# A window-attention block with a depthwise 3x3: all taps on VectorE, norms centred by quarter-array products

### What is the reference?

```python
# layer 0, per image, windows of 8x8 tokens, 4 heads of 16, C = 64
xn  = layernorm(x)                            # over the 64 channels of a token
q, k, v = xn @ qkv_w + qkv_b                  # per window
o   = softmax(q k^T / 4 + bias) v
x1  = x + o @ proj_w + proj_b
xn2 = layernorm(x1)
ffn = gelu(xn2 @ ffn_w1 + ffn_b1) @ ffn_w2 + ffn_w2_b
y   = x1 + ffn + depthwise3x3(x1) + dw_b      # zero padding
# layer 1
lf  = tanh(bn(mean(y) @ conv_w.T))            # 9 taps for each of 8 groups
out = (sum of the 9 reflected neighbours of y by lf) * ... + y * (lamb_h + 1)
```

### What was edited?

All eight off-centre taps of both half tiles go to VectorE. The first half's taps of tile T are placed in the feed-forward of T (four between the row maxima, four behind the `add_ff`s), the second half's in the rounds of T+1. ScalarE's products and GpSimd's additions go. The norms' mean product (128x128, all ones by 1/64) and VectorE's subtraction are replaced by a product with the 64x64 centring matrix, two for each chunk, with odd chunks crossing the halves; ScalarE squares straight from PSUM. `apply1` and `apply2` multiply the uncentred `x_in` and `x1`. `STATS_AT` goes from 3 to 2, and both halves of the residual's centre tap (`centre_f`) go ahead of `take_qk(g, 2)`.

```diff
-STATS_AT = 3
+STATS_AT = 2
-PRODUCTS_AT = ((0, 1), (2,), (3,), (4,), (5, 6), (7,), (), ())
@@ gpsimd
-            def taps(t, first, end):
...
-                    pool.wait_ge(S["product"], 2 * POOL_N * t + n + 1)
-                    fr = f[:, HALF * half:HALF * half + HALF, :]
-                    tt(fr, fr, products[n % 4], add).then_inc(S["conv_pool"], 1)
             for t in range(TILES):
-                if t:
-                    taps(t - 1, 0, POOL_N)
                 if t < LAST:
                     root(t + 1)
-                if t:
-                    taps(t - 1, POOL_N, 2 * POOL_N)
-                if t < LAST:
                     pool.wait_ge(S["x1_ready"], 4 * t + 4)
                     residual_input(t + 1)
                 power(second_norm(t), "pow_ready")
@@ tensor
-            def norm_mean(kind, t, k, rhs):
-                if NORM_BEFORE[kind, t, k]:
-                    pe.wait_ge(S["ln_read"], NORM_BEFORE[kind, t, k])
-                mm(ps[:, NORM_BANK[kind, t, k], :], mean_all[:], rhs, start=True, stop=True).then_inc(S["ln_mm"], 1)
+            def norm_centre(kind, t, pair, rows_of):
+                for k in (2 * pair, 2 * pair + 1):
+                    bank_free((kind, t, k))
+                for k in (2 * pair, 2 * pair + 1):
+                    for s, h in halves():
+                        to = (upper, lower)[(s + k) % 2]
+                        last = mm(ps[to, NORM_BANK[kind, t, k], :], centre[h, 64 * s:64 * s + 64], rows_of(k)[h],
+                                  start=True, stop=True)
+                    last.then_inc(S["ln_mm"], 1)
@@ tensor, the rounds
-                        for k in (2 * i, 2 * i + 1):
-                            if T and i == 0:
-                                pe.wait_ge(S["f_ready"], 4 * T - 1 + k)
-                            norm_mean("mean1", T + 1, k, x_chunk(k))
+                            if T:
+                                pe.wait_ge(S["f_ready"], 4 * T)
+                        norm_centre("mean1", T + 1, i, x_chunk)
@@ scalar
-            def square(k, d, read):
-                act.wait_ge(S["ln_read"], read)
-                actf(sq[:, BANK * k:BANK * k + BANK], d[:, BANK * k:BANK * k + BANK], ACT.Square).then_inc(
+            def square(kind, t, k):
+                n = first_norm(t) if kind == "mean1" else second_norm(t)
+                if k == 0 and n > 1:
+                    act.wait_ge(S["var_ready"], n - 1)
+                act.wait_ge(S["ln_mm"], NORM[kind, t, k] + 1)
+                actf(sq[:, BANK * k:BANK * k + BANK], ps[:, NORM_BANK[kind, t, k], :], ACT.Square).then_inc(
                     S["squared"], 1)
-                    if more and 1 <= i <= 2:
-                        for k in (2 * i - 2, 2 * i - 1):
-                            square(k, z1_flat, NORM["mean1", g, k] + 1)
-                    if T:
-                        for n in PRODUCTS_AT[i]:
-                            product(n)
+                    if more and i < 2:
+                        for k in (2 * i, 2 * i + 1):
+                            square("mean1", g, k)
@@ vector
+                def tap(t, n):
+                    dve.wait_ge(S["f_ready"], 4 * t + n_added[0])
+                    if n or t:
+                        dve.wait_ge(S["conv_dve"], HALF_TAPS * t + n)
...
+                    r0 = HALF * (n // len(TAPS))
+                    conv_tap(TAPS[n % len(TAPS)], HALF, x1_of(t)[:, r0:r0 + HALF + 2, :],
+                             f_of(t)[:, r0:r0 + HALF, :]).then_inc(S["conv_dve"], 1)
                 for i in range(QUADS):
-                    if more and i == 0:
-                        dve.wait_ge(S["x_loaded"], 16 * T + 32)
-                        d1(g, 0)
-                        d1(g, 1)
-                    if T and i == 0:
-                        main_tap(0)
...
-                    if T and 1 + i < 2 * DVE_N:
-                        main_tap(1 + i)
+                    if T:
+                        tap(T - 1, QUADS + i)
                 residual(T, 3)
...
                 next_max(0, 0, 1)
-                d2(0)
-                d2(1)
-                d2(2)
-                d2(3)
                 next_max(0, 2)
...
                 apply2(0)
                 apply2(1)
                 next_max(2, 2, 3)
+                if more:
+                    tap(T, 0)
                 last_halves(4, 6)
                 apply2(2)
                 apply2(3)
-                next_max(3, 0, 1, 2, 3)
+                if more:
+                    tap(T, 1)
+                next_max(3, 0, 1)
+                if more:
+                    tap(T, 2)
+                next_max(3, 2, 3)
+                if more:
+                    tap(T, 3)
...
                     for k in range(NCH):
                         add_ff(k)
+                        n_added[0] += 1
+                        tap(T, 4 + k)
```

More of the change, by code:

```diff
@@ L41 @@
 HALF = WS // 2
-L0_DVE_TAPS, L0_POOL_TAPS = TAPS[:4], TAPS[4:]
-STATS_AT = 3
+HALF_TAPS = 2 * len(TAPS)
+STATS_AT = 2
 SPREAD_AT = 6
-PRODUCTS_AT = ((0, 1), (2,), (3,), (4,), (5, 6), (7,), (), ())
 RES_AT = (2, 4, 6)
@@ L72, in norm_events @@
         order += [("scale2", t, k) for k in range(NCH)]
-    number, bank, before, last = {}, {}, {}, [0, 0]
+    number, bank, read, before = {}, {}, {}, {}
+    last, count = [None, None], {"squared": 0, "ln_read": 0}
     for n, event in enumerate(order):
[L75 to L80, removed]
+        by = "squared" if event[0].startswith("mean") else "ln_read"
+        number[event], bank[event] = n, event[2] % 2
+        count[by] += 1
+        read[event] = count[by]
+        before[event], last[bank[event]] = last[bank[event]], (by, count[by])
+    return number, bank, read, before
+NORM, NORM_BANK, NORM_READ, NORM_BEFORE = norm_events()
 def first_norm(t):
@@ L120, in bass_window_block @@
         mean_all = sb("mean_all", [128, 128])
+        mean_swap = sb("mean_swap", [128, 32])
         pick_row = sb("pick_row", [128, NCH, 128], BF16)
@@ L152, in bass_window_block @@
         k2 = rows_in[:, 4096:6144].rearrange("p (w m) -> p w m", m=64)
-        mean_32 = mean_all[:, 48:80]
+        mean_32 = (mean_all[:, 48:80], mean_swap[:])
         var_t = sq[:, 0:BANK]
@@ L212, in bass_window_block @@
         f_banks = (3, 6, 7, 2)
[L213 to L217, removed]
         y_dram = nc.dram_tensor("y_scratch", [128, HROWS, IMG], F32, kind="Internal").ap()
@@ L225, in bass_window_block @@
             score_mm exp_done pv_mm o_step o_ready proj_mm xb_ready x1_ready f1_mm gelu_done f2_mm
-            f_ready conv_dve conv_pool conv_last product x1_shift f_shift f_centre y_done y_stored seam_x y_top_kept y_top_done
+            f_ready conv_dve conv_last x1_shift f_shift f_centre y_done y_stored seam_x y_top_kept y_top_done
             last_row seam_y last_tile_acc last_row_acc mean_ready lf_mm lf_act lf_dve sh_spread sh_mm const_ready
@@ L297, in _ @@
                     sp.wait_ge(S["xb_ready"], t + 2)
-                    sp.wait_ge(S["ln_read"], NORM["mean1", t + 1, NCH - 1] + 1)
+                    sp.wait_ge(S["ln_read"], NORM_READ["scale1", t + 1, NCH - 1])
                     load_x(t + 2)
@@ L468, in hi, with bank_free @@
                 return ap.bitcast(BF16)[:, 1::2]
-            def norm_mean(kind, t, k, rhs):
-                if NORM_BEFORE[kind, t, k]:
-                    pe.wait_ge(S["ln_read"], NORM_BEFORE[kind, t, k])
-                mm(ps[:, NORM_BANK[kind, t, k], :], mean_all[:], rhs, start=True, stop=True).then_inc(S["ln_mm"], 1)
+            def bank_free(event):
+                if NORM_BEFORE[event]:
+                    signal, count = NORM_BEFORE[event]
+                    pe.wait_ge(S[signal], count)
+            def norm_centre(kind, t, pair, rows_of):
[7 more added lines that the diff above has]
+                    last.then_inc(S["ln_mm"], 1)
             def norm_stats(n, q_out=0):
@@ L480, in norm_stats @@
                 for k in range(NCH):
-                    last = mm(ps[32 * k:32 * k + 32, stat_bank, :], mean_32, sq[:, BANK * k:BANK * k + BANK],
+                    last = mm(ps[32 * k:32 * k + 32, stat_bank, :], mean_32[k % 2], sq[:, BANK * k:BANK * k + BANK],
                               start=True, stop=True)
@@ L503, in project_qk @@
             def project_qk(g, k):
-                pe.wait_ge(S["ln_read"], NORM["scale1", g, max(k, 1)] + 1)
+                pe.wait_ge(S["ln_read"], NORM_READ["scale1", g, max(k, 1)])
                 if k % 2:
@@ L640, in up @@
             def up(T, k):
-                pe.wait_ge(S["ln_read"], NORM["scale2", T, k] + 1)
+                pe.wait_ge(S["ln_read"], NORM_READ["scale2", T, k])
                 for hc in range(HC):
@@ L660, in down @@
                 else:
-                    pe.wait_ge(S["ln_read"], NORM["scale2", T, k + 2] + 1)
+                    pe.wait_ge(S["ln_read"], NORM_READ["scale2", T, k + 2])
                 for hc in range(HC):
@@ L673, in _ @@
```

(105 more changed lines are left out.)

### What did one profiled run look like?

One profiled execution on the slowest core, in us unless ns is written; L12 is line 12 of the kernel. 1 busy time (PEld: TensorE's weight loads), 2 busy tenths in 40 slices (PEclk: granted clock), 3 DMA queues, 4 the chain that ended last, 5 costly groups with the idle time before them and its releaser, 6 DMA issues.

```text
span 1643.2 us, 41218 instructions; the slowest of 8 cores (1632.7 to 1643.2 us)
## 1 busy us (share of the span) xinstructions
PE 1344.0 (82%) x18106; PEld 667.4 (41%) x18106; DVE 1066.2 (65%) x1846; ACT 958.6 (58%) x1386; POOL 581.8 (35%) x271
## 2 busy tenths in 40 slices
PE   2588979898888889897989798888979897955983
PEld 1254534444353535353444444353535353422331
DVE  4355666757584857566675758584867667677852
ACT  0426656565666665665656575666666665633664
POOL 1112352525261625345252535161625435330000
PEclk9788999999998999899999999998999899976897
DMA  1000000101000000001010100000000000054896
GB/s 46 27 2 29 2 27 2 49 2 48 6 28 27 28 27 28 27 12 43 2 53 1 53 2 32 22 28 27 28 27 28 27 2 27 2 150 90 241 281 165
DMA packets 43558, 71.71 MB, mean 44 GB/s; under 512 B 4716, under 2 KB 39156, under 8 KB 39412
## 3 DMA queue, kind: packets, MB, share of 16 engines
q1 hardware_dynamic: 39692, 52.14, 11.3%
q10 hardware_dynamic: 3688, 16.93, 2.6%
HBM read 34.84 MB, written 33.62 MB: 42 GB/s over the span
## 4 chain that ended last, share of the span: by engine, by line
PE 51%; DVE 35%; issue 4%; SPq 4%; ACT 2%; DMA 1%; ACTq 1%; POOL 1%; DVEq 0%; POOLq 0%
PE ps L654 9%; PE ps L473 8%; PE ps L667 7%; DVE f L1089 5%; DVE rows_in L1089 5%; PE ps L512 4%; PE ps L573 4%; DVE den_t L1199 3%; PE ps L537 3%; DVE den_b L1201 3%; SPq L342 3%; DVE mx L1072 3%; DVE den_t L1197 3%; PE ps L522 3%; PE ps L543 2%
## 5 line engine op out<-in xcount | busy, mean ns | idle before, releaser
L381 POOL TENSOR_TENSOR rstd<-var,half_neg 128x32 f32<-128x32 f32 x32 | 174.0, 5439 | 319.2 <-DVE var L1054 319.2
L868 ACT ACTIVATE rows_in<-ps 128x512 f32<-128x512 f32 x256 | 139.0, 595 | 228.2 <-PE ps L573 227.9
L1072 DVE TENSOR_REDUCE mx<-ps 128x8 bf16<-128x512 f32 x256 | 167.1, 685 | 79.1 <-PE ps L543 78.5
L919 ACT ACTIVATE rows_in<-ps,hidden 128x512 f32<-128x512 f32 x256 | 156.8, 687 | 87.9 <-PE ps L654 87.8
L417 POOL TENSOR_TENSOR rows_in<-rows_in,z 128x1024 f32<-128x1024 f32 x32 | 87.7, 2742 | 220.1 <-ACT z L858 212.8
L793 ACT ACTIVATE rows_in<-ps,vecs,qmask 128x512 f32<-128x512 f32 x128 | 99.5, 778 | 110.1 <-PE ps L512 108.0
L654 PE MATMUL ps<-z,w 64*128 64x512 f32 x512 | 154.0, 728 | 7.3 <-DVE z L1152 7.3
L573 PE MATMUL ps<-rows_in 32*64 32x128 f32 x4096 | 155.5, 293 | 0.0
L417 POOL TENSOR_TENSOR f<-f,z 128x1024 f32<-128x1024 f32 x28 | 78.2, 2792 | 185.5 <-ACT z L858 184.4
L1089 DVE SCALAR_TENSOR_TENSOR f<-x,channels,f 128x1024 f32<-128x1024 f32 x72 | 129.9, 1816 | 0.2
L573 PEld LDWEIGHTS ps<-rows_in 32*64 32x64 f32 x4096 | 122.2, 143 | 14.7 <-issue 3.1
(11 more groups left out here) (202 smaller groups left out, 2547.7 us busy)
## 6 DMA issues: line engine op xcount, KB each, us to landing
rows_out<-in_x SPq DMA_DIRECT2D x16, 1024.0 KB, 4.6
out<-rows_out SPq DMA_DIRECT2D x56, 192.0 KB
rows_in<-y_scratch SPq DMA_DIRECT2D x10, 1024.0 KB, 9.3
y_scratch<-f ACTq DMA_DIRECT2D x8, 1024.0 KB, 4.1
y_scratch<-rows_in ACTq DMA_DIRECT2D x7, 1024.0 KB, 3.9
rows_in<-y_scratch SPq DMA_DIRECT2D x3, 896.0 KB, 12.5
rows_in<-y_scratch SPq DMA_DIRECT2D x3, 768.0 KB, 16.3
out<-rows_out SPq DMA_DIRECT2D x28, 60.0 KB
```

Source lines behind the costliest of these rows:

```text
L381: return tt(rstd[:], var[:], half_neg[:], ALU.pow).then_inc(S[signal], 1)
L868: actf(prob[:, 2 * (i % 2) + hp, :], ps[:, s_bank + hp, :], ACT.Exp).then_inc(S["exp_done"], 1)
L919: actf(hid[:, k % 2, j, :], ps[:, f_banks[j], :], ACT.Gelu, bias=b_1[:, j // 2:j // 2 + 1]).then_inc(S["gelu_done"], 1)
L1072: V.tensor_reduce(mx[:, 8 * n:8 * n + 8], ps[:, s_bank + n % 2, :].rearrange("p (w m) -> p w m", w=8), AX.X, ALU.max).then_inc(S["guard_ma ...
```

### How long did it take before?

| | before |
|---|---|
| time, median of 3 | 1642.81 us (1642.66 to 1645.63) |
| profiled execution | 1645.04 us, span 1643.2 us |
| busy, of the span | PE 1344.0 (82%), DVE 1066.2 (65%), ACT 958.6 (58%), POOL 581.8 (35%) |
| chain that ended last | PE 51%, DVE 35%, issue 4%, SPq 4%, ACT 2% |
| GpSimd additions of products (L417) | 2.4 to 2.8 us each, 120 in all |
| VectorE taps (L1089) | 72 of 1816 ns mean, 64 of 1911 ns mean |
| mean granted clock of TensorE, this core | 0.915 |

### What was predicted before the run?

The prediction took TensorE and VectorE to bound the kernel in turn, VectorE in the attention rounds. Savings of 5 + 2.5 - 1, about 6.5 to 7.5 us in 15 tiles, 100 to 115 us, gave 1530 us, range 1485 to 1585.

### Did it help?

Change in run time: -5.6%.

| | before | after |
|---|---|---|
| time, median | 1644.22 us | 1554.88 us |
| ratio, 95% interval | | 0.9437 [0.9421, 0.9454] |
| profiled execution | 1645.04 us, span 1643.2 us | 1555.97 us, span 1554.2 us |
| granted clock, by core | 0.915 to 0.925 | 0.936 to 0.947 |

The kernel is 5.6% faster: about 93 us of 1644. Runs in which one die ran at a clearly lower granted clock are left out of the ratio.

What follows compares the result with a forecast made beforehand.

Steps and rivals of the forecast that it cites:

- main mechanism: Attention rounds: VectorE is slower than TensorE while GpSimd adds; a tap takes 2.46 or 2.58 us beside an addition, 1.28 without.
- The rounds become 5 us shorter: Attention rounds: eight taps stay on VectorE, four subtractions go, GpSimd is silent but for its roots; 5 us less per tile.
- ScalarE's squares: Attention rounds: each squaring of a pair stands in ScalarE's queue ahead of the next exponentials, some 1.5 us twice.
- A pair of centring products takes 1.0 us instead of 1.91: Norms on TensorE: centred products run four at a time on quarters of the array, about 1.0 us a pair against 1.91.
- The stretch up to the second norm's variance is 2.5 us shorter: Second norm: without its subtractions the stretch shortens by about 2.5 us; the 5.4 us power and the splitting stay.
- Eight taps in the feed-forward cost 1 us of TensorE: Feed-forward: VectorE's eight taps, 9.5 us, mostly fit in idle time; delayed row maxima cost TensorE 1 us.
- The strongest other way: Feed-forward: eight taps land wholly on the chain, 143 us against 115 saved, about 1670 us; chance of slower 0.03.
- The three terms: Each of 15 tiles: 5 + 2.5 - 1, about 6.5 to 7.5 us saved, 100 to 115 us in all.
- a regained clock: Whole kernel: fewer idle gaps may give back some of the granted clock, 0.92 in a tile; no time given.
- The tail: End of the kernel, outside the 15 tiles' savings: unchanged.

### Why was the prediction right, and which terms were mis-sized?

Forecast were 1530 us, 1485 to 1585; measured 1554.9. The direction and the main mechanism held; the saving was 89 us by the medians and not the 113 of the central figure.

Below, a tile has three stages: the rounds (eight of them: scores, exponentials, values and projection, with the 3x3 of the tile before and the next tile's first norm between them), the norm (up to the second norm's rows) and the feed-forward. Means per tile are of core 3, tiles 2 to 14. A tap is one of the 3x3's multiply-and-add operations on 128x1024 values.

**The main cause.** GpSimd's additions held up VectorE's operations that ran beside them, and VectorE is on the chain in the attention rounds. Before, a tap beside an addition took mostly 2.4 to 2.8 us against 1.28 us alone, and with the copies that were caught the hold-up was 6.5 us in a tile; after, a tap takes 1276 ns. With eight additions a tile on an unused buffer put back into the changed kernel, the rounds of a tile went from 38.8 back to 45.5 us (43.8 before the change), the tile from 82.0 to 88.8, and cores at a granted clock of 0.92 to 0.93 took 1642 to 1649 us instead of 1540 to 1554. The last tile shows it without any norm in its rounds: 40.2 us before, 39.6 with the additions back, 31.7 with only the taps changed, 31.6 after the whole change. There the additions kept VectorE busy for 38.4 us instead of 28.0 with the same 54 instructions, while TensorE's granted clock was 0.99 with them and 0.95 without: the time went into VectorE's hold-up, not into the clock.

The Trainium skill, SBUF — State Buffer, section "Who interferes with whom", says that a VectorE instruction with two SBUF inputs contends with a GpSimd instruction that reads SBUF, that one in a two-port mode, which a copy can enter, contends with GpSimd, and that one with at most one SBUF input outside those modes does not. The traces agree beside the additions: taps went from 1.28 to mostly 2.4 us and more, copies from 0.29 to 1.7 to 2.4 us, but the product with one of its inputs in PSUM stayed at 0.42 us and the transposes at 0.45; in which mode the copy ran no trace shows. The same section has the pair of ports held for the whole instruction; here GpSimd's power, 5.44 us long and with inputs in SBUF, left the taps beside it at 1.27 to 1.32 us in every run, so in this case the measurement decides.

**"The rounds become 5 us shorter": right in size (43.8 to 38.8), wrong in its parts.** From the first round's transpose to the last residual, as the forecast had read the rounds, it is 37.7 to 33.4 us; the other 0.7 us lies ahead of the first round. I had charged ScalarE's squares, which feed the variance and stand ahead of the exponentials in its queue, with 1.5 us twice. The trace shows no cost of them: the first pair ended 0.9 us and the second 2 us before the next scores were there (core 4).
```profile
676.87 1.09 ACT L844 ACTIVATE rows_in<-ps 128x512 f32<-128x512 f32 x2 [0.92 <-PE ps L563]
677.86 1.08 ACT L775 ACTIVATE rows_out<-ps 128x512 f32<-128x512 f32 x2
680.92 1.09 ACT L844 ACTIVATE rows_in<-ps 128x512 f32<-128x512 f32 x2 [1.98 <-PE ps L563]
```
What took that room is the first norm's rows: before the last scores TensorE waits for VectorE's transpose, which stands behind a whole round. From the sixth round's start to the seventh's it is 7.3 us in most tiles (8.7 to 8.9 in a few), against 3.1 to 4.0 elsewhere. This wait was there before the change, when the interval was 8.9 us; I had not priced it.
```profile
618.47 0.38 PE L481 MATMUL ps<-rstd_rows,pick_row 128*128 128x512 bf16 x1 [2.59 <-DVE rstd_rows L1025]
```

**"A pair of centring products takes 1.0 us instead of 1.91": right.** The chain that ended last, where TensorE waited for nothing, shows the second pair of the first norm:
```profile
676.81 1.02 PE ps L461 x8
```
**"The stretch up to the second norm's variance is 2.5 us shorter": mis-sized, 2.1 us up to its rows (21.2 to 19.1), with the taps changed as well; 1.8 with the norms changed alone.** The products and the missing subtractions save their time, but the second pair must now wait until ScalarE has squared the first, since both use the same banks. The chain that ended last, and TensorE's timeline at the same place (the products themselves take 1.09 us; the rest of the 2.20 is the wait for the second pair's squares):
```profile
632.91 1.09 ACT rows_out L775 x2
634.14 2.20 PE ps L461 x8
```
```profile
634.14 1.09 PE L461 MATMUL ps<-rows_in,shapes 64*64 64x512 f32 x8 [0.43 <-ACT rows_out L775]
```

**"Eight taps in the feed-forward cost 1 us of TensorE": right.** VectorE's busy time there went from 8.4 to 17.6 us and the stretch from 23.3 to 24.1 us. (The forecast had read 11.9 busy of 26 us from a window that reached into the next tile; there was more room than it said.) With the eight taps of the feed-forward left out of the changed kernel it took 1547.6 us, only 7 us less. The strongest other way, that 143 us of taps land on the chain, is thereby excluded.

**Where the shortfall lies.** The three terms, 5 + 2.5 - 1, are 6.5 us a tile, 97.5 us in 15 tiles. Measured were 5.0 + 2.1 - 0.8, 6.3 us in each of 14 tiles; the last tile as a whole gave 6.5 us, and the span of core 3 fell by 94. The forecast wrote 6.5 to 7.5 us a tile and 100 to 115 in all (15 times these are 98 to 113) and then went by the upper end: 1530 is 113 us below 1642.8, and no term stands for the last 15 of them. It named only a regained clock. The granted clock did rise (in tiles 3 to 13 of core 3 from 0.94 to 0.98; in the rounds 0.95 to 0.99, in the norm 0.96 to 1.00, in the feed-forward 0.91 to 0.93), but what it gave is already inside the differences of the three stages. The tail, put as unchanged, grew: from the last tile's last addition to the end it is 137.7 us instead of 135.9.

**What I did not see: the two halves of the change need each other.** With the taps alone changed the kernel took 1607.5 us (38 us less by the ratio), with the norms alone 1652.7 us (6 more than the 1647.1 of the kernel before beside it), with both 1554.9 us. The rounds of a tile took 43.8 us before, 40.4 with the taps changed, 46.3 with the norms changed and 38.8 with both; their mean granted clock was 0.95, 0.98, 0.93 and 0.99. The norms save 1.6 us there once GpSimd is silent and cost 2.5 while it adds. The changed kernel with additions put back, which has no products on ScalarE, is at 45.5 as well, so GpSimd's additions are enough to turn the saving into a loss; ScalarE's products are not needed for it. The traces suggest how, but this is argued and not tested: without the subtractions the additions meet the normalisation's copy more often, which then takes 1.7 to 2.4 us instead of 0.3 (hold-ups by copies 4.9 us a tile instead of 1.0, of all kinds 7.9 instead of 6.5), and TensorE, kept waiting 2.1 us in one place, then works at its lower clock for some us. How much each of the two weighs stays open.

### What carries over to other kernels?

Before GpSimd gets a share of elementwise work, look at what VectorE does beside it: if it has two SBUF inputs or is a copy from SBUF to SBUF, and VectorE is on the chain, the share can cost VectorE almost what it takes over. Here eight additions a tile held VectorE up by 6.5 us before the change and by 8.4 when put back; eight taps of its own take 10.2. Replacing 120 additions of 2.3 to 3.3 us on GpSimd by 120 more taps of 1.28 us on VectorE paid because as many taps could go to a stage where TensorE was the limit. Saving work beside such a conflict may gain nothing until the conflict is gone, so parts of a change are to be timed together as well as alone.

### What did the runs show of the hardware that was not expected?

A wait of TensorE can cost again behind itself, or not. The same twelve products after the wait for the first norm's rows took 1.48 us in one kernel and 2.75 us in another, after waits of about 2.4 us in both; these are the levels of 2.4 and 1.2 GHz. So the wait just before does not decide the level alone. A pattern of stretches at the lower clock can repeat in every tile: with the additions put back, core 1 took 92.2 us in every tile at a granted clock of 0.89, core 3 88.8 us at 0.94, in the same execution and with the same program. Core 1's feed-forward and norm were slower too (24.7 and 21.4 us against 24.2 and 19.1). What put one core into the one pattern and its neighbour into the other is not known. The Trainium skill, TensorE: Matmul & The Clock Gate, section "What's actually happening", has the engine idle or cold at 1.2 GHz and warm at 2.4 GHz; the two durations of the same products agree with these levels.

The additions stretched a copy of 0.29 us to 2.43 us, about an addition's own length, and transposes (0.45 us), reciprocals (0.25) and products with an input in PSUM (0.42) not at all. Row maxima never ran beside an addition. It went the other way too: an addition that started while a tap was running took 3.2 to 3.3 us, all others 2.3 to 2.5. GpSimd's power, which also reads SBUF, stretched no tap, copy or row maximum beside it.
